# Tap weights of the two half chunks in separate partitions: spreading matmuls as row tiles

**Profile.** How to read it: one execution, slowest core, us unless ns; L and a number is a source line. 1 busy time by engine, 2 the same in 40 slices (tenths; PEclk the granted TensorE clock), 3 DMA queues, 4 the chain that set the end, 5 groups by cost and what they waited for, 6 DMA issues and landing times.

```text
span 5118.6 us, 90129 instructions
## 1 busy us (share of the span) xinstructions
PE 4914.6 (96%) x24966; PEld 2328.3 (45%) x24966; DVE 4676.8 (91%) x5203; ACT 2662.3 (52%) x4069; POOL 4065.1 (79%) x2053
## 2 busy tenths in 40 slices
PE   5888868999999999999999999999999999999999
PEld 2444445444444444444444444444444444444433
DVE  6888878999999999999999999999999999999887
ACT  6999954544444444444444444454444444544433
POOL 2111117989898989898989999898989898989887
PEclk9999967999999999999999999999999999999999
DMA  8888851111111111111111111111111111111000
GB/s 160 242 242 242 243 164 52 63 55 62 63 55 62 63 54 63 54 62 63 58 59 63 61 55 63 54 63 62 54 63 63 54 63 54 63 63 55 37 26 29
DMA packets 157191, 412.60 MB, mean 81 GB/s; under 512 B 31520, under 2 KB 60192, under 8 KB 157152
## 3 DMA queue, kind: packets, MB, share of 16 engines
q1 hardware_dynamic: 141952, 360.03, 22.3%
q0 software_dynamic: 15200, 52.07, 3.2%
HBM read 257.86 MB, written 154.14 MB: 80 GB/s over the span
## 4 chain that ended last, share of the span: by engine, by line
PE 85%; DMA 5%; DVE 3%; ACT 3%; issue 3%; SPq 0%; DVEq 0%; POOLq 0%; ACTq 0%; POOL 0%
PE acc L930 45%; PE wide L908 22%; PE acc L923 7%; PE pt L886 5%; DMA conv_sums<-iin 3%; PE pu L897 3%; ACT x L399 2%; PE wide L855 2%; DMA xin<-in_x 1%; PE pt L946 1%; DVE prod L735 1%; DVE iin L582 1%; DVE x L595 1%; DMA iin<-conv_sums 0%; ACT iin L393 0%
## 5 line engine op out<-in xcount | busy, mean ns | idle before, releaser
L735 DVE SCALAR_TENSOR_TENSOR prod<-x,cfn,wide 128x896 f32<-128x896 f32 x2016 | 2258.2, 1141 | 126.8 <-PE wide L908 107.1
L930 PE MATMUL acc<-xa,w2t 128*64 128x448 f32 x4480 | 2092.7, 566 | 0.0
L930 PE MATMUL acc<-xb,w2t 128*64 128x448 f32 x4480 | 2046.8, 563 | 0.0
L908 PE MATMUL wide<-ut,sel 128*128 128x448 f32 x4032 | 1381.7, 424 | 15.5 <-DVE prod L735 14.7
L362 POOL TENSOR_TENSOR part<-part,prod 128x896 f32<-128x896 f32 x448 | 1101.6, 2459 | 255.6 <-DVE prod L744 251.5
L362 POOL TENSOR_TENSOR z<-z,prod 128x896 f32<-128x896 f32 x448 | 1129.1, 2520 | 0.0
L908 PEld LDWEIGHTS wide<-ut,sel 128*128 128x128 f32 x4032 | 626.7, 190 | 1058.4 <-issue 655.9
L431 ACT ACTIVATE x<-y,col 128x896 f32 (+1 forms) x224 | 234.1, 1045 | 975.0 <-DVE y L678 975.0
L930 PEld LDWEIGHTS acc<-xb,w2t 128*64 128x64 f32 x4480 | 486.2, 136 | 551.9 <-issue 545.2
L855 PE MATMUL wide<-x,y 128*64 128x448 bf16 x5376 | 556.1, 357 | 131.3 <-DVE x L595 128.5
L930 PEld LDWEIGHTS acc<-xa,w2t 128*64 128x64 f32 x4480 | 470.9, 136 | 334.4 <-issue 322.2
(11 more groups left out here) (129 smaller groups left out, 4925.8 us busy)
## 6 DMA issues: line engine op xcount, KB each, us to landing
xin<-in_x SPq DMA_DIRECT2D x448, 224.0 KB, 3.7
xin<-in_x SPq DMA_DIRECT2D x224, 448.0 KB, 3.4
out<-fin SPq DMA_DIRECT2D x224, 448.0 KB, 3.8
conv_sums<-iin POOLq DMA_DIRECT2D x224, 224.0 KB, 3.5
iin<-conv_sums SPq DMA_DIRECT2D x224, 224.0 KB, 3.6
fin<-in_L_conv_w SPq DMA_DIRECT2D x2, 144.0 KB, 7.8
z<-in_L_conv_w POOLq DMA_DIRECT2D x2, 144.0 KB, 7.7
fin<-in_L_conv_w POOLq DMA_DIRECT2D x2, 144.0 KB, 6.9
```

The source lines that it names most:

```text
L735: nc.vector.scalar_tensor_tensor(prod[:, (TAPS * s + k) % RING], x1[:, n % 2, ds(m * 2 * ROWS + (s * ROWS + k // K), ROWS), k % K:k % K + ...
L908: i = nc.tensor.matmul(wide[:, (TAPS * s + k) % 2, HR * h:HR * h + HR, 0:W], sel[:, k, :], ut[:, s, HR * h:HR * h + HR, :], start=True, st ...
L930: mm = nc.tensor.matmul(acc[C * img:C * img + C, HR * h:HR * h + HR, 0:W], w2t[:, img, p, :], src[:, s, HR * h:HR * h + HR, 2 * p:2 * p + ...
```

**Timings so far.**

| | before |
|---|---|
| median of 3 runs | 5122.89 us (5119.49 to 5132.84) |
| profiled execution's own span | 5118.6 us |
| TensorE busy | 4914.6 us (96%) |
| VectorE busy | 4676.8 us (91%) |
| GpSimd busy | 4065.1 us (79%) |
| ScalarE busy | 2662.3 us (52%) |
| spreading matmuls, L908 | 4032, busy 1381.7 us |
| products, L735 | 2016, busy 2258.2 us |

**Computes.**

```python
s = jnp.einsum('bchw,tc->bthw', x, sw) + sb[None, :, None, None]
s = filter_norm(s, axis=1)
...
for idx in range(TAPS):
    i, j = (idx // K, idx % K)
    out = out + xp[:, :, i:i + H, j:j + W] * s[:, idx:idx + 1] * cf[:, :, idx, None, None]
a = jnp.where(out >= 0, out, 0.1 * out)
y = jax.lax.conv_general_dilated(a, w2, (1, 1), ((0, 0), (4, 4)), dimension_numbers=('NCHW', 'OIHW', 'NCHW'))
y = y + b2[None, :, None, None]
return x + y
```

**Change tried.** The high and low tap weights of rows 4 to 7 of a chunk go to partitions 64 to 99 of `ut`, those of rows 0 to 3 stay in partitions 0 to 35. The selector is built a second time in partitions 64 to 99 (four more selects on GpSimd at the start). Each of the two spreading matmuls of a tap contracts over 36 partitions, one from partition 0 and one from partition 64, where both had contracted over all 128, of which 92 held zeros. Outputs, buffers, order and waits are the same.

```diff
@@ -310,10 +310,11 @@
                 step = 1 + len(cleared)
                 pool.wait_ge(pool_step, step)
                 chosen = [(ident_f[:, :], 1.0, 0, [[-1, 128]])]
-                for part in range(PARTS):
-                    for img in range(2):
-                        chosen.append((sel_f[:, :, C * img:C * img + C], 1.0, -(SROW * part + TAPS * img),
-                                       [[-1, TAPS], [0, C]]))
+                for half in range(2):
+                    for part in range(PARTS):
+                        for img in range(2):
+                            chosen.append((sel_f[:, :, C * img:C * img + C], 1.0,
+                                           -(C * half + SROW * part + TAPS * img), [[-1, TAPS], [0, C]]))
                 for shift in (0, C, -C):
                     chosen.append((avg[:, :], 0.5, shift, [[-1, 128]]))
                 for v, fill, base, pattern in chosen:
@@ -465,7 +466,7 @@
 
             def take_turned(t, o, s, h):
                 act.wait_ge(turned, t * 2 + (2 * o + h + 1))
-                nc.scalar.activation(ut[0:UROW, s, HR * h:HR * h + HR, :],
+                nc.scalar.activation(ut[C * h:C * h + UROW, s, HR * h:HR * h + HR, :],
                                      pu[0:UROW, 0:HR * W].rearrange("p (r w) -> p r w", r=HR), ACT.Copy)\
                     .then_inc(ut_ready, 1)
 
@@ -905,8 +906,10 @@
                 if live or k >= 2:
                     pe.wait_ge(products, p + (s * TAPS + k - 1))
                 for h in range(2):
-                    i = nc.tensor.matmul(wide[:, (TAPS * s + k) % 2, HR * h:HR * h + HR, 0:W], sel[:, k, :],
-                                         ut[:, s, HR * h:HR * h + HR, :], start=True, stop=True)
+                    at = C * h
+                    i = nc.tensor.matmul(wide[:, (TAPS * s + k) % 2, HR * h:HR * h + HR, 0:W],
+                                         sel[at:at + UROW, k, :], ut[at:at + UROW, s, HR * h:HR * h + HR, :],
+                                         start=True, stop=True)
                 i.then_inc(wide_ready, 1)
 
             def conv1(t, o, s, a, b, reuse):
```

**Estimate beforehand.** VectorE's busy time, 945 in 1000 us, was taken as the limit; its waits for spreading, about 60 us, a little less because taps 3 to 5 gain nothing, come off: 5123 - 50, predicted 5073 us, between 5025 and 5180.

**After the run.** Slower: a run takes 2.5% more time than it did.

| | before | after |
|---|---|---|
| median | 5125.19 us (5119.49 to 5132.84, 4 runs) | 5254.11 us (5248.60 to 5260.59, 4 runs) |
| profiled execution's own span | 5118.6 us | 5255.4 us |
| TensorE's clock at 1.2 GHz after the first 840 us | 89 us in 17 stretches | 316 us in 75 stretches |

The ratio of after to before is 1.0248, 95% interval 1.0231 to 1.0264: slower by 2.5%, where about 1% faster was forecast.

A forecast was written before the change was run, and what follows sets the result against it.

The forecast's parts named there:

- The row tiles can run side by side: In each tap's pair of spreading matmuls, two row tiles in different banks overlap, saving about 2 us a step.
- The strongest way to the other side: Row tiles do not overlap, eight tiling changes add 1.1 us a step, 0.7 reaching the end: about 5280 us; slower, 0.21.
- TensorE gains 0.9 us a step: TensorE's step of eight rows shortens by about 0.9 us net, taps 1, 2, 7 and 8 gaining most.
- eight more changes of tiling: Per step, eight added array-tiling changes around taps 0 and 3 to 6, about 0.14 us each, cost TensorE 1.1 us.
- What VectorE waited for TensorE: VectorE's waits for spreading, 0.28 us a step, come off the span: 1.5% of 4150 us, about 60 us.
- VectorE's 945 us in 1000 remain the limit: After the first stage, VectorE's busy time of 945 us in 1000 still bounds the kernel after the change.
- The clock: TensorE's granted clock after the first stage, given as 0.99 in the forecast.

**Why the prediction was wrong.**

**The main cause.** The change turned round the order in which VectorE and GpSimd do operations on SBUF that exclude each other, and that order costs more than quicker spreading saves. The first of these operations is VectorE's low part of the tap weights (what the rounded high part leaves over of them), between its products 1 and 2. In the kernel before it was issued 0.1 us after GpSimd's last addition of a chunk had begun, in some steps up to 0.4 us after, and ran behind it. Now it often goes ahead (under 1 us long in 92 of 201 steps, against 1 before), and VectorE is 1.9 us further on while GpSimd is not. VectorE, now early, reaches its leaky step, the leaky ReLU of the chunk before, while GpSimd's next addition is already ready, and is passed over. The leaky step lasts 4.6 us instead of 2.2 us in 73 steps; the products behind it are late, and GpSimd waits 2.2 us for them. These steps take 20.6 us instead of 18.8 us, and that is the loss. The number that shows it: with the row tiles kept and one wait added, so that the low part is issued just behind the start of GpSimd's last addition, the kernel took 5111.05 us, ratio to the kernel before 0.9964 (0.9951 to 0.9976), where the changed kernel has 1.0248. Over all chunks of the changed kernel's trace 75 of the 77 long leaky steps come in a chunk in which the low part went first, and 2 in the 120 in which it didn't. In the kernel before, forcing the low part ahead gave 187 passed-over leaky steps and 5751.81 us, part of which is the price of the forcing wait itself. That products which end slightly earlier are what first lets the low part go ahead is my reading of the traces; what fits it is that with the second matmul of every pair issued twice, so that the spreading is slow again, no leaky step came late.

**"The row tiles can run side by side."** Right. A pair lasts 0.47 us where it lasted 0.62 to 0.67 us, and the spreading's busy time fell from 1381.7 to 976.1 us. The strongest way to the other side was that the row tiles don't overlap and the added changes of the tiling cost 0.7 us a step; its 5280 us lies near the measured 5254 us by accident.

**"TensorE gains 0.9 us a step, after 1.1 us for eight more changes of tiling."** The kind was right, the size too large. TensorE's own step went from 18.83 to 18.37 us, 0.46 us. A row-tile pair releases TensorE after 0.40 us whatever comes next (0.46 and 0.60 us before), but the way in from the full array costs more than I had priced: from the matmuls that turn the weights back to a pair it is 0.38 us where it was 0.29 us. The Trainium skill, "TensorEngine Tiling (Array Packing)", section "Key Properties", says that changing the tiling mode drains TensorE; the old 0.60 us ahead of column tiles against 0.46 us ahead of the full array agree. In a kernel in which all these changes stay, 5111 us was reached, so they are not what made it slower.

**"What VectorE waited for TensorE, 0.28 us a step, comes off the span, and VectorE's 945 us in 1000 remain the limit: 5123 - 50."** This is the step that failed. I treated VectorE's busy time of 94% as work and its waits as the room above it. But part of the busy time was waiting for GpSimd inside an instruction: the low part, 112x144 elements, took 2.17 us and takes 0.30 us alone. What holds the two engines is the chain in which they take turns: GpSimd's seven additions of 2.05 us and 0.4 us of normalizing are 14.8 us, and in the other 4 us of a step GpSimd is held up by VectorE's operations or waits for the sum of the last two products (1.11 us). A reduction of 0.41 us put into the kernel before, ahead of the leaky step, cost 0.14% (5126.96 us against 5120.18 us), so VectorE's busy time was not the limit. Two limits lay side by side: TensorE, which ran without a gap at 18.83 us a step, and this chain, which sets 18.79 us. With TensorE quicker and the order kept, the step went only from 18.83 to 18.79 us, and TensorE got idle time, 13.6 us in 1000 us. Only in the last 13 steps, in which VectorE and GpSimd have less to do, did the quicker spreading shorten the step, from 17.85 to 17.04 us. And since who goes first hung on 0.1 us in most steps, less waiting could mean another order, a term that the forecast didn't have.

**The clock.** The forecast held it at 0.99; it was 0.96. In the step shown it fell from 1.00 to 0.50 behind a wait of 1.54 us for a late product, and with the order put back the time at 1.2 GHz went from 316 to 152 us, so most of it follows from the same cause. Its price is small. Of the changed kernel's long steps, those in which the clock stayed at 2.4 GHz took 20.73 us (17 steps) and those with 3.4 us at 1.2 GHz took 20.63 us (48 steps). Only the stretches of 6.8 us cost something: two steps of 19.57 and 21.38 us instead of 20.63 and 18.80 us, 1.5 us more, eight times, 12 of the 137 us. With the leaky step forced ahead of GpSimd's third addition, steps of 19.22 us came at full clock. Contracting over 64 rows instead of 36 changed neither time nor clock (5256.71 us).

**What stays open.** By what rule a waiting VectorE operation or GpSimd's next one is taken isn't settled. Over the traces a leaky step was served first nearly always where the product that readies GpSimd's addition ended 0.85 us or more after the running addition's start, and mostly passed over where it ended earlier; there are exceptions on both sides. The Trainium skill, "SBUF — State Buffer", section "Who interferes with whom", says that the order of issue decides who blocks; here, in the step of the changed kernel read above, the leaky step began 1.55 us ahead of GpSimd's third addition (2119.39 and 2120.94 us), while the second held SBUF, and went behind the third, so that the measurement decides against it as a rule for who is next in a queue.

**What to carry to other kernels.**

Where a busy engine has a small instruction that lasts as long as another engine's large one (0.30 us of work in 2.17 us), its busy share hides a wait. The bound to compute then is the chain of the two engines taking turns, next to the gapless time of any other engine, here 18.79 and 18.83 us; relieving one of two limits so close brings only their difference. Before speeding up an engine outside that chain, look how close the decisions of order are: here it was 0.1 us in most steps, and the quicker engine cost 2.5%. If an order is worth having, state it with a wait on an event that lies before the moment at which the order must hold: with a wait on the end of GpSimd's last addition VectorE went on 0.3 us too late and the kernel took 6106 us, with one on the addition before it 5111 us.

**What the runs showed of the hardware that I had not expected.**

- Two row tiles of 36 partitions and 448 columns in different PSUM banks end in 0.47 us, one full-array matmul of that size in 0.42 us.
- An operation of VectorE that waits behind a running GpSimd addition can be passed over by the next one too: 4.6 us instead of 2.2 us for the leaky step.
- A lower TensorE clock can cost nothing: 3.4 us at half clock in a 20.6 us step left its length as it was (20.63 us, against 20.73 us at full clock).
- Less work and less waiting on one engine can settle into a regular cycle of three steps (18.81, 18.88, 20.63 us) that is slower in the mean than a steady step of 18.83 us.
